# The last group's path to the experts' rows in two halves, and its weights and table pieces at another place in VectorE's order

### What does this kernel compute?

```python
x = x + _L0_xattn_ref(_layernorm(x), ctx_1024, ctx_1024, ...)
x = x + _L0_ffn_ref(_layernorm(x), router_w, w1, b1, w2, b2)

# inside _L0_ffn_ref
router_logits = jnp.einsum('bth,eh->bte', x, router_w)
topk_values, topk_indices = jax.lax.top_k(router_logits, 2)
topk_weights = jax.nn.softmax(topk_values)
h1 = jax.nn.gelu(jnp.einsum('bth,efh->btef', x, w1) + b1)
expert_outputs = jnp.einsum('btef,ehf->bteh', h1, w2) + b2
mixed_output = sum over the two chosen experts of expert_outputs * topk_weights
```

### Which lines change?

The last group's chain is done for sequences 0 and 1, and then for sequences 2 and 3; the other seven groups keep theirs. Each half does each step on two sequences, in slots given by tables of their own. The first half's normalised rows are put into free space of `mixing`, the second half's stay in `xnC`. The last group's 8 scatters are ordered by halves. The weights of the last group (`gates`) move from slot 33 of the chain to behind the table in the second phase, and four operations of the table that need no counts (`one`, `num`, `mine`, `at`) move into slot 131 of the first phase.

```diff
+CHAINS = [(_g, 0, GS) for _g in range(GROUPS - 1)] + [(GROUPS - 1, 0, GS // 2), (GROUPS - 1, GS // 2, GS)]
+CHAIN = {"eps": 24, "xn": 25, "cxt": 26, "lg": 27, "order": 28, "sel": 29, "tanh": 30, "cum": 30, "base": 31, "slot": 32}
+CHAIN_FIRST_HALF = {"eps": 20, "xn": 22, "cxt": 23, "lg": 24, "order": 25, "sel": 26, "tanh": 27, "cum": 26, "base": 27,
+                    "slot": 27}
+CHAIN_SECOND_HALF = {**CHAIN, "xn": 26}
...
+            def rows_of(g, b):
+                if g == GROUPS - 1 and b < GS // 2:
+                    return mixing[:, (8 + b) * 128:(9 + b) * 128]
+                return xnC[:, b, :]
...
-                            b = GS * g + k % GS
-                            pool.wait_ge(S["c_pos"], g + 1)
-                            pool.indirect_dma_start(
-                                xs, bass.IndirectOffsetOnAxis(slot_in[:, k // GS, b:b + 1], 0),
-                                xnC[:, k % GS, :], None).then_inc(S["c_sc"], 16)
+                            halved = g == GROUPS - 1
+                            h, b = (k // 2 % 2, k // 4 * 2 + k % 2) if halved else divmod(k, GS)
+                            at = GS * g + b
+                            pool.wait_ge(S["c_pos"], g + 1 + (halved and k // 4))
+                            pool.indirect_dma_start(xs, bass.IndirectOffsetOnAxis(slot_in[:, h, at:at + 1], 0),
+                                                    rows_of(g, b), None).then_inc(S["c_sc"], 16)
...
-                    g = group_at(s, 25)
-                    if g is not None:
-                        if g:
+                    chain = chain_at(s, "xn")
+                    if chain:
+
+                        c, g, lo, hi = chain
+                        if c and hi == GS:
                             dve.wait_ge(S["c_sc"], 16 * 2 * GS * g)
-                        ln_tails(dve, 2, ALL, xb[:, g % 3, :, :], xnC, "c_rs", g + 1, "c_xn")
...
                     g = group_at(s, 33)
-                    if g is not None:
-                        here = slice(GS * g, GS * g + GS)
...
+                    if g is not None and g < GROUPS - 1:
+                        gates(dve, g, g + 1)
+
+                    if s == UNITS + 3:
+                        link(dve, nc.vector.memset(one, 1.0))
+                        link(dve, nc.vector.tensor_tensor_scan(num, one[:, 0:ROUNDS], one[:, 0:ROUNDS], 0.0, ALU.mult, ALU.add))
+                        link(dve, nc.vector.tensor_scalar(tile_mine, maskb[:, 0, :], 0.0, None, ALU.is_ge))
+                        link(dve, nc.vector.tensor_reduce(tile_at, tile_mine, AX.X, ALU.add))
...
-                link(dve, nc.vector.memset(one[:, :], 1.0))
-                link(dve, nc.vector.tensor_tensor_scan(num[:, :], one[:, 0:ROUNDS], one[:, 0:ROUNDS], 0.0, ALU.mult, ALU.add))
...
-                link(dve, nc.vector.tensor_scalar(mine[:, :], maskb[:, 0, :], 0.0, None, ALU.is_ge))
-                link(dve, nc.vector.tensor_reduce(at, mine[:, :], AX.X, ALU.add))
...
                 nc.vector.tensor_copy(tab[0:3, :], P[0:3, 7, 0:128]).then_inc(S["m_tab"], 1)
+
+                gates(dve, GROUPS - 1, len(CHAINS))
                 dve.wait_ge(S["ld_m"], 16 * (FC + 4))
                 dve.wait_ge(S["m_tab"], 2)
```

More of the change, by code:

```diff
@@ L162, in local_at, with chain_at @@
     return None
+CHAINS = [(_g, 0, GS) for _g in range(GROUPS - 1)] + [(GROUPS - 1, 0, GS // 2), (GROUPS - 1, GS // 2, GS)]
[3 more added lines that the diff above has]
+CHAIN_SECOND_HALF = {**CHAIN, "xn": 26}
+def chain_at(slot, name):
+    for c, (g, lo, hi) in enumerate(CHAINS):
+        steps = CHAIN if hi - lo == GS else (CHAIN_SECOND_HALF if lo else CHAIN_FIRST_HALF)
+        if slot == SLOTS * g + steps[name]:
+            return c, g, lo, hi
+    return None
 def uses_of(table, first, last):
@@ L169, in uses_of @@
         for name, offset in table.items():
-            g = group_at(s, offset)
+            if name in CHAIN:
+                chain = chain_at(s, name)
+                g = chain[0] if chain else None
+            else:
+                g = group_at(s, offset)
             if g is not None:
@@ L238, in decoder @@
         zero = sb("zero", [128, 128])
+        sel, rank, pos, gate, gated = [sb(n, [128, GS, E]) for n in ("sel", "rank", "pos", "gate", "gated")]
         st = sb("st", [128, 3, GS, 6])
@@ L377, in decoder, with gates @@
         xnC = sb_shared("xnC", N).rearrange("p (b n) -> p b n", b=GS)
+        one, num, tile_mine, tile_at = [mixing[:, at:at + n] for at, n in ((1280, ROUNDS * E), (1280 + ROUNDS * E, ROUNDS),
+                                                                           (1664, 128), (1792, 1))]
+        def gates(dve, g, half_tanh):
+            here = slice(GS * g, GS * g + GS)
+            dve.wait_ge(S["c_th"], half_tanh)
+            link(dve, nc.vector.tensor_scalar(rank[:, :, :], rank[:, :, :], 0.5, 0.5, ALU.mult, ALU.add))
+            link(dve, nc.vector.tensor_tensor(gate[:, :, :], sel[:, :, :], rank[:, :, :], ALU.mult))
+            link(dve, nc.vector.tensor_tensor(pos[:, :, :], pos[:, :, :], bcast(slot[:, 0, here], 2, E), ALU.is_equal))
+            link(dve, nc.vector.tensor_tensor(gated[:, :, :], gate[:, :, :], pos[:, :, :], ALU.mult))
+            link(dve, nc.vector.tensor_reduce(gate_a[:, here], gated[:, :, :], AX.X, ALU.add))
+            link(dve, nc.vector.tensor_tensor(gated[:, :, :], gate[:, :, :], gated[:, :, :], ALU.subtract))
+            link(dve, nc.vector.tensor_reduce(gate_b[:, here], gated[:, :, :], AX.X, ALU.add))
         def first_phase():
@@ L425, in first_phase @@
             lg = sb1("lg", [128, GS, E])
-            rank = sb1("rank", [128, GS, E])
             lgsum = sb1("lgsum", [128, GS])
-            sel = sb1("sel", [128, GS, E])
             selb = sb1("selb", [128, GS, E], BF16)
-            gate = sb1("gate", [128, GS, E])
-            gated = sb1("gated", [128, GS, E])
-            pos = sb1("pos", [128, GS, E])
             g_gt = sb1("g_gt", [128, GS, E, E])
@@ L629, in pool_program @@
                                                 ALU.add).then_inc(S["a_xb"], 1)
-                    g = group_at(s, 24)
-                    if g is not None:
-                        ln_pow(pool, 2, 0, GS, "c_ve", g + 1, "c_rs")
+                    chain = chain_at(s, "eps")
+                    if chain:
+                        c, g, lo, hi = chain
+                        ln_pow(pool, 2, lo, hi, "c_ve", c + 1, "c_rs")
                     for k in range(2 * GS):
@@ L748, in tensor_program @@
                         transposed(flat(xn[:, :, :]))
-                    g = group_at(s, BANK7["cxt"])
-                    if g is not None:
[L751 to L757, removed]
+                    chain = chain_at(s, "cxt")
+                    if chain:
+                        c, g, lo, hi = chain
+                        bank7_free("cxt", c)
+                        pe.wait_ge(S["c_xn"], GS * g + hi)
+                        for b in range(lo, hi):
+                            m = nc.tensor.transpose(bank7[:, b * T:(b + 1) * T], rows_of(g, b), ident[:, :])
+                        m.then_inc(S["b7"], 1)
+                    chain = chain_at(s, "lg")
+                    if chain:
+                        c, g, lo, hi = chain
+                        bank7_free("lg", c)
+                        for b in range(lo, hi):
                             m = nc.tensor.matmul(bank7[:, b * E:(b + 1) * E], tT[:, b * T:(b + 1) * T], rw[:, :],
@@ L760, in tensor_program @@
                         m.then_inc(S["b7"], 1)
[L761 to L765, removed]
-                        chosen = selb[:, :, :].rearrange("p b e -> p (b e)")
[L767 to L771, removed]
+                    chain = chain_at(s, "cum")
+                    if chain:
+                        c, g, lo, hi = chain
+                        bank7_free("cum", c)
+                        pe.wait_ge(S["c_sel"], c + 1)
+                        chosen = selb[:, :, :].rearrange("p b e -> p (b e)")
+                        nc.tensor.matmul(bank7[:, lo * E:hi * E], tri[:, :], chosen[:, lo * E:hi * E], start=True, stop=False)
+                        for k in range(1, hi - lo):
+                            nc.tensor.matmul(bank7[:, (lo + k) * E:hi * E], ones[:, :], chosen[:, lo * E:(hi - k) * E],
+                                             start=False, stop=(k == hi - lo - 1))
+                        for b in range(lo, hi):
                             m = nc.tensor.matmul(bank7[:, GS * E:GS * E + E], ones[:, :], selb[:, b, :],
-                                                 start=(b == 0), stop=(b == GS - 1))
+                                                 start=(b == lo), stop=(b == hi - 1))
                         m.then_inc(S["b7"], 1)
@@ L927, in scalar_program @@
                         nc.scalar.copy(gs[:, :], bank7).then_inc(S["b7_read"], 1)
-                    for name, dst in (("o", on), ("og", tT[:, :]), ("xt", xTb[:, :]), ("cxt", tT[:, :])):
```

(101 more changed lines are left out.)

### Where does the old version spend its time?

One profiled execution on the slowest core, in us unless ns is written; L12 is line 12 of the kernel. 1 busy time (PEld: TensorE's weight loads), 2 busy tenths in 40 slices (PEclk: granted clock), 3 DMA queues, 4 the chain that ended last, 5 costly groups with the idle time before them and its releaser, 6 DMA issues.

```text
span 1565.6 us, 42909 instructions
## 1 busy us (share of the span) xinstructions
PE 1394.0 (89%) x15465; PEld 1048.4 (67%) x15465; DVE 1162.8 (74%) x2760; ACT 1101.5 (70%) x2898; POOL 602.4 (38%) x678
## 2 busy tenths in 40 slices
PE   2258999999999999999994899989999999999995
PEld 0124777777677776777774799956667667776663
DVE  3899879898888978786565243466688888887765
ACT  1126998889888888998993466657666776776752
POOL 0002423353443424320103535446655655544452
PEclk9999999999999999999997899979999999999997
DMA  6644141332214223002012322230101010000000
GB/s 173 154 100 102 42 102 49 76 75 64 67 49 103 54 68 75 15 25 65 15 35 71 99 71 79 64 100 16 30 11 33 14 38 9 23 23 3 22 9 14
DMA packets 82173, 87.57 MB, mean 56 GB/s; under 512 B 15281, under 2 KB 71473, under 8 KB 77489
## 3 DMA queue, kind: packets, MB, share of 16 engines
q1 hardware_dynamic: 74352, 72.60, 18.5%
q0 software_dynamic: 4096, 8.40, 1.9%
q10 hardware_dynamic: 3520, 3.84, 0.8%
HBM read 64.89 MB, written 17.83 MB: 53 GB/s over the span
## 4 chain that ended last, share of the span: by engine, by line
PE 73%; DVE 15%; issue 4%; DMA 3%; ACT 3%; ACTq 1%; SPq 0%; DVEq 0%; POOL 0%; POOLq 0%
PE P L1890 9%; PE P L830 8%; PE P L697 7%; PE P L681 5%; PE P L812 4%; PE P L1954 3%; PE P L683 3%; PE P L1387 3%; PE P L789 3%; PE P L800 3%; PE P L1908 3%; PE P L1420 3%; PE P L784 3%; PE P L1852 2%; PE P L1978 2%
## 5 line engine op out<-in xcount | busy, mean ns | idle before, releaser
L882 ACT ACTIVATE pr<-P,nm 128x256 f32<-128x256 f32 x512 | 237.3, 489 | 3.7 <-DVE nm L1025 3.7
L2103 ACT ACTIVATE et<-P 128x1024 f32<-128x1024 f32 x128 | 131.1, 1024 | 100.8 <-PE P L1897 100.5
L1025 DVE TENSOR_REDUCE nm<-P 128x4 f32<-128x1024 f32 x128 | 156.4, 1222 | 50.9 <-PE P L683 50.7
L318 POOL TENSOR_TENSOR rstd<-ve,mhalf 128x4 f32<-128x4 f32 (+2 forms) x80 | 75.4, 944 | 239.4 <-DVE ve L313 237.2
L866 ACT COPY ptS<-P 128x512 f32<-128x512 f32 x256 | 136.4, 584 | 30.3 <-PE P L697 29.8
L697 PE MATMUL P<-ident,pr 128*128 128x128 f32 x1024 | 139.3, 279 | 8.7 <-issue 6.6
L857 ACT ACTIVATE pr<-pr,ri 128x256 f32<-128x256 f32 x256 | 118.7, 522 | 37.0 <-DVE pr L1016 36.3
L1479 ACT ACTIVATE hT<-P,mixing 128x128 f32<-128x128 f32 x284 | 80.9, 367 | 71.8 <-PE P L1387 71.7
L681 PE MATMUL P<-kt_w,qt 64*128 64x128 f32 x1024 | 126.8, 309 | 2.8 <-ACT pr L882 2.7
L697 PEld LDWEIGHTS P<-ident,pr 128*128 128x128 f32 x1024 | 109.8, 141 | 25.2 <-issue 12.9
L604 POOL TENSOR_TENSOR kv_qk<-kv_qk,r_w 128x512 f32<-128x512 f32 x48 | 61.0, 1272 | 164.3 <-DVE pr L1016 164.3
(11 more groups left out here) (345 smaller groups left out, 4026.6 us busy)
## 6 DMA issues: line engine op xcount, KB each, us to landing
kv_qk<-scr_v SPq DMA_DIRECT2D x16, 1024.0 KB, 8.0
r_w<-scr_r SPq DMA_DIRECT2D x16, 1024.0 KB, 10.7
xt<-scr_xs SPq DMA_DIRECT2D x71, 64.0 KB, 1.8
scr_ys<-yt SPq DMA_DIRECT2D x71, 64.0 KB
x<-in_x SPq DMA_DIRECT2D x8, 256.0 KB, 9.8
scr_v<-mixing SPq DMA_DIRECT2D x8, 256.0 KB, 2.0
scr_r<-mixing SPq DMA_DIRECT2D x8, 256.0 KB, 2.0
xb<-in_x SPq DMA_DIRECT2D x8, 256.0 KB, 4.4
```

What stands on the lines that cost most here:

```text
L882: e = nc.scalar.activation(pr[:, s % 3, h * KEYS:(h + 1) * KEYS], scores(s)[:, h // 2, (h % 2) * KEYS:(h % 2 + 1) * KEYS], ACT.Exp, bias=n ...
L1025: nc.vector.tensor_reduce(nm[:, s % 3, 0:4].rearrange("p (a h) -> p a h", a=2), scores(s).rearrange("p a (h k) -> p a h k", k=KEYS), AX.X, ...
L2103: nc.scalar.activation(et[:, u % 4, :, :, :], scoresT, ACT.Exp).then_inc(S["h_exp"], 1)
```

### How long did it take before?

| | before |
|---|---|
| median of 3 runs, us | 1564.65 |
| the profiled execution's own time / its span, us | 1567.62 / 1565.6 |
| busy: PE, DVE, ACT, POOL | 89%, 74%, 70%, 38% |
| chain that ended last, by engine | PE 73%, DVE 15%, issue 4%, DMA 3%, ACT 3% |
| 852.50 to 864.10 us: PE busy, PE clock, POOL busy | 0.38 us, 0.50, 9.19 us |
| 872 to 950 us: PE busy, PE clock | 75.52 us, 1.00 |
| last group's weights, L1177 to L1183 (7 operations) | 852.39 to 853.92 us |
| constants of the table, L1511 and L1512 | 855.78 to 856.32 us |
| constants of the table, L1518 and L1519 | 857.53 to 858.08 us |
| scatters of group 6, L638, the last four | begin 834.90, 836.16, 837.42, 838.69 us |
| rstd of the last group, L318 POOL | 841.62 to 842.66 us |
| 9 zero stores, L1290, from issue to landing | 1.6 us |

### What was predicted before the run?

One chain from last softmax to first expert tile was taken to count, with SyncE's queue as new bound; the first tile's load some 4.4 us earlier, experts merely shifted, gave 1560.3 us, between 1558.2 and 1562.6 us.

### Faster or slower?

Change in run time: -0.22%.

The changed kernel takes 1562.06 us (median of 20 runs, 1558.51 to 1565.11). Beside it the kernel before takes 1565.49 us (20 runs, 1563.52 to 1569.33). The ratio is 0.9978, with a 95% interval of 0.9971 to 0.9984: 3.4 us less, between 2.5 and 4.5 us by the ends of that interval (0.0016 and 0.0029 of 1565.49).

A forecast was written before the change was run, and what follows sets the result against it.

The forecast's parts named there:

- faster by over 0.2%: Whole kernel: the case of a gain above 0.2%, given chance 0.68, against 0.26 for within 0.2% and 0.06 for slower.
- the constants' place: Four table operations moved up on VectorE: said to sit where it mostly waits, costing 0.2 us at most.
- Two ends, the later one counts: Before the first tile's load: last scatter, begun at 861.70 us, bounds; tile table at 861.56 is next; the change moves both.
- The new bound: Before the first expert tile: SyncE's zero rows, then its table read, bound the load at 859.6 to 859.8 us.
- The second half's slots: Last group's router and slot work: second half's slots ready at about 851.6 us, 0.9 us earlier than before.
- The expert stage runs as before, shifted: Everything behind the first tile's load: unchanged, only moved earlier with that load, some 4.4 us.
- strongest way to slower: Start of the experts: TensorE gets its full clock back 16 us later, loses 8 us, 1568.3 us in all.

### Why was the prediction right, and where it was not?

It forecast 1560.3 us (4.4 us less), with faster by over 0.2% as the likeliest case. Measured are 1562.06 us against 1565.49 us, 3.4 us less (2.5 to 4.5 us). The direction and the range held; 3.4 us is 0.22%, and the interval (0.16 to 0.29%) reaches below the 0.2% as well. The term for the constants' place and the step that nothing changes behind the first tile were wrong, and they erred in opposite directions: more was gained at the load than foreseen (5.0 instead of 4.4 us), and less of it arrived. That the total came within 1.8 us is in part luck.

**The main cause.** The first tile's load used to wait for the last of eight scatters, each 1.27 us behind the other, which all began after the last group's slots. Cutting the group's chain in two lets three of them begin while the second half is still being worked out, and the fourth as it ends. With this alone the load began 3.8 us sooner after the attention's last steps (23.66 instead of 27.46 us from the addition of sequence 1); in the kernel's time this part alone is not shown, with a ratio of 0.9996 and an interval of 0.9986 to 1.0006. With VectorE's new order alone it began no sooner (27.69 us), and the kernel took 1565.36 us against 1565.24 us. With both it begins 5.0 us sooner (22.46 us), and the kernel takes 3.4 us less.

**Two ends, the later one counts: right.** The prediction had the scatters' landing and VectorE's tile table as two ends that lie 2.4 us apart, and both had to move. The run with the order alone shows it: the table was ready 2.9 us sooner and the time stayed. So does the one with the halves alone: there the chain to the load runs through the table.

**The new bound: nearly right.** It was put at SyncE's own queue, which stores the zero rows and then reads the table. The queue it is, but by the landing of the last zero store (1.71 us from its issue) and not by the reading of the table. The last scatter was to land 1.2 us ahead of the load (858.5 against 859.7 us); it landed 0.2 us ahead of the last zero store (859.83 and 860.03 us). So the scatters are still almost the bound, and as an estimate zero stores that ended sooner would by themselves gain 0.2 us. The load was foreseen 4.4 us sooner and is 5.0 us sooner.

**The second half's slots: right way, too small.** 0.9 us sooner were foreseen and 1.2 us were measured, though the constants held them back by 0.9 us. With the constants out of the way they came 13.55 us after the addition, 2.1 us sooner than before. The first half's router product took 0.61 us for four multiplications, being still at full clock, where the kernel before took 1.87 us for eight at half clock.

**The constants' place at 0.2 us at most: wrong.** The prediction placed the four operations in a stretch where VectorE mostly waits. They stand behind the addition for which it waits, ahead of the statistics that need it. That held the first half's power on GpSimd, behind which two scatters of the group before stand in order, and the landing of the last of these holds the second half's rows. With the same operations one slot earlier, ahead of the addition, the load began 0.7 to 0.9 us sooner again (21.55 us from the addition, against 22.24 and 22.46 us in two executions of the changed kernel). That kernel took 1559.92 us where the changed kernel took 1560.73 us on the same chip; the intervals of these two overlap (0.9956 to 0.9978, 0.9967 to 0.9992), so in the whole time the difference is not shown.

**"The expert stage runs as before, shifted": the step that failed.** It put what happens behind the first tile at nothing. The load began 5.0 us sooner and the kernel is 3.4 us faster (2.5 to 4.5 us), so about 0.5 to 2.5 us of the gain were lost behind the load. Where is not settled, since single executions differ in it. In the profiled execution of the changed kernel TensorE's clock took longer to come back from half (57 products in the first 10 us instead of 64), and 4.3 us of the 5.0 were left 18 us later. In a second execution of the same kernel the clock was no later than before (66 products), and the whole gain at the load was there. In both the distance then grew by 0.9 and 1.1 us by 927 us of the span, at full clock, as TensorE waited less for tile loads. After that the kernels met half the clock in different places: in the profiled one 1.6 us more gained near 1050 us, 1.2 us lost near 1145 us, 1.1 us lost in the last stretch. The prediction's own strongest way to slower, a later return of the clock at the experts' start, priced there at 8 us, came in one of two executions, at 0.7 us.

With extra products that kept TensorE busy through the gap the experts began at full clock (73 products in the first 10 us). By 878.6 us that had gained 1.1 us in the kernel before and 0.6 to 1.7 us in the changed one, and yet neither kernel was faster: 1570.37 instead of 1565.56 us for the kernel before, and for the changed one a ratio of 0.9995 to the kernel before instead of 0.9978. So the half clock at the start is a true cost of about 1 us there, but not one that can simply be taken out of the time. The difference of the two kernels with TensorE kept busy, 1570.37 and 1564.72 us, was 5.6 us, near the 5.0 us gained at the load. Their intervals are too wide to call that more than agreement.

**What stays open.** With the halves alone 3.8 us were gained at the load, yet 11 runs show 1.5 us by the medians and at most 2.2 us by the interval; its profiled execution kept 3.5 us. Single executions of one kernel lie up to 10 us apart (1560.39 to 1570.13 us in 33 runs of the kernel before). The granted clock goes with that: 0.980 in the fastest of these runs, 0.973 in the slowest, and as an estimate 0.007 of 1565 us is 11 us. Which stretches lose the clock, and why in one execution and not in the next, was not found.

### What carries over to other kernels?

Where a stage begins when several things are ready, write down for each when it is ready, landing times included, and price a change by the last of them: here the new order of VectorE's work by itself gained nothing and was still needed for the whole. Small work moved "into idle time" must stand ahead of what the engine waits for, not behind it. And do not judge a few microseconds by one trace: here single executions of one kernel differed by up to 10 us, with a granted clock of 0.973 to 0.980, and part of what was won at the load did not arrive at the end.

### What did the runs show of the hardware?

- TensorE's granted clock fell in a busy stretch: 0.83 in 10 us with 9.61 us busy, after 15 us with 13.50 us busy at 1.00 (the changed kernel with extra products for TensorE). The Trainium skill, "TensorE: Matmul & The Clock Gate", section "What's actually happening", has the clock throttled by default and released by activity; the gap between the phases agrees with that (0.50 granted while TensorE was idle), this fall does not.
- More work for TensorE in an idle gap of the kernel before made the whole kernel slower, though its next stage began at full clock: 1565.56 to 1570.37 us.
- A power of 128 by 2 elements on GpSimd took 0.72 and 0.81 us, one of 128 by 4 took 1.04 us. A scatter that began 0.2 us behind such a power took 1.09 us instead of 0.96.
- The last group's eight scatters of 128 rows in the changed kernel began every 1.26 to 1.34 us, and each landed 2.2 to 2.8 us after its start.
